# Attention with its loops over groups and heads written out, and constant waits

**Profiler page.** The page is one execution under the profiler, slowest core; times in us unless marked ns, Lnnn a source line. Parts: engine busy times, 40 slices in busy tenths (PEclk is TensorE's granted clock), DMA queues, the critical chain, the costliest instruction groups (busy, mean ns, idle before and its releaser), DMA issues. The chain is left out here.

```text
span 3056.1 us, 79632 instructions
## 1 busy us (share of the span) xinstructions
PE 2858.5 (94%) x27108; PEld 2624.0 (86%) x27108; DVE 1978.2 (65%) x4248; ACT 1610.8 (53%) x3444; POOL 1262.4 (41%) x1539
## 2 busy tenths in 40 slices
PE   6999987999998998999999899889899999999999
PEld 6999986777777777777777777779899999999999
DVE  7633226888888888888888888867444344444443
ACT  4433226888887887888788788834211111111110
POOL 3200007777776776777777777455000000000000
PEclk9999997999999999999999999999999999999999
DMA  4568673122121221212212211068511014311001
GB/s 157 183 205 258 198 235 101 41 53 65 35 64 39 55 60 34 65 49 45 65 35 60 57 38 49 24 222 284 181 47 47 31 46 146 117 46 46 31 32 47
DMA packets 274783, 274.72 MB, mean 90 GB/s; under 512 B 98240, under 2 KB 247232, under 8 KB 274432
## 3 DMA queue, kind: packets, MB, share of 16 engines
q1 hardware_dynamic: 265232, 229.99, 25.7%
q0 software_dynamic: 9328, 41.29, 4.3%
HBM read 172.36 MB, written 98.87 MB: 89 GB/s over the span
## 5 line engine op out<-in xcount | busy, mean ns | idle before, releaser
L806 POOL TENSOR_TENSOR pr_o<-rel 128x384 f32<-128x384 f32 x864 | 706.0, 842 | 145.4 <-DVE max L906 115.2
L916 DVE TENSOR_TENSOR pT_lo<-turn_ps,pT_hi 128x384 fp32r<-128x384 f32 x1296 | 659.6, 551 | 128.3 <-ACT pT_hi L955 128.2
L955 ACT ACTIVATE pT_hi<-turn_ps 128x384 fp32r<-128x384 f32 x1296 | 589.6, 491 | 258.4 <-PE turn_ps L859 256.8
L968 ACT ACTIVATE probs<-probs,negmax 128x768 f32<-128x768 f32 x648 | 604.4, 933 | 16.6 <-DVE negmax L921 16.6
L859 PEld LDWEIGHTS turn_ps<-ident,probs 64*128 64x128 f32 x7776 | 385.0, 140 | 191.2 <-issue 146.8
L859 PE MATMUL turn_ps<-ident,probs 64*128 64x64 f32 x7776 | 465.9, 229 | 87.4 <-DVE halves L926 63.8
L875 PE MATMUL out_ps<-pT_hi,values 64*128 64x384 f32 x2592 | 518.1, 378 | 0.1
L875 PE MATMUL out_ps<-pT_lo,values 64*128 64x384 f32 x2592 | 462.4, 334 | 0.0
L906 DVE CUSTOM_DVE_ANT_0 probs<-score_ps,pr_o 128x768 f32<-128x768 f32 x432 | 412.8, 956 | 74.6 <-PE score_ps L820 37.0
L806 POOL TENSOR_TENSOR bias<-rel 128x384 f32<-128x384 f32 x432 | 354.5, 842 | 53.6 <-DVE max L906 53.6
L1412 ACT ACTIVATE pr_o<-ml_h_ps,ml_b 128x384 f32<-128x384 f32 x96 | 55.8, 582 | 498.2 <-PE ml_h_ps L1230 498.2
(11 more groups left out here) (144 smaller groups left out, 5303.1 us busy)
## 6 DMA issues: line engine op xcount, KB each, us to landing
qk_parts<-qkv_parts SPq DMA_DIRECT2D x72, 384.0 KB, 2.8
ml_raw<-in_w_up SPq DMA_DIRECT2D x16, 1152.0 KB, 6.2
ml_raw<-in_w_down SPq DMA_DIRECT2D x16, 1152.0 KB, 5.3
rel_q<-qk_parts POOLq DMA_DIRECT2D x48, 288.0 KB, 4.7
v_parts<-qkv_parts SPq DMA_DIRECT2D x36, 384.0 KB, 3.1
queries<-qk_parts SPq DMA_DIRECT2D x72, 192.0 KB, 3.5
keys<-qk_parts SPq DMA_DIRECT2D x48, 288.0 KB, 5.5
keys<-qk_parts SPq DMA_DIRECT2D x72, 192.0 KB, 3.5
```

Of the source, the lines that this page charges most:

```text
L806: last = pool.tensor_tensor(bias[c][:, half * CH:(half + 1) * CH].rearrange("p (a h w) -> p a h w", h=BH, w=BW), rows, cols, ALU.add)
L916: v.tensor_tensor(in_token_order(pT_lo[kt % 6][:, :]), turned_half[kt % 2], in_token_order(pT_hi[kt % 6][:, :].bitcast(F32)), ALU.subtract ...
L955: act.activation(in_token_order(pT_hi[kt % 6][:, :]), turned_half[kt % 2], ACT.Copy).then_inc(hi_done, 1)
L968: act.activation(at, at, ACT.Exp, bias=nmax[tile][:, 0:1], accum_out=sums[p2][:, qt, c:c + 1]).then_inc(exped, 1)
```

**Timings so far.**

| what | value |
|---|---|
| time, median of 3 runs | 3053.92 us (3047.89 to 3057.58) |
| profiled execution | 3057.72 us, span 3056.1 us |
| TensorE matmul, busy | 2858.5 us (94%) |
| VectorE, ScalarE, GpSimd busy | 1978.2, 1610.8, 1262.4 us |
| first and last start of a score matmul (L820) | 470.7 and 1958.8 us |
| weight loads of the transposes (L859), idle before, put down to issue | 146.8 us |
| instruction DMA queue q8 | 3.23 MB |

**Reference program.**

```
attn  = (q * scale) @ k.T                        # per head: 2304 x 2304
rel_h = einsum('bhwc,hkc->bhwk', r_q, Rh)
rel_w = einsum('bhwc,wkc->bhwk', r_q, Rw)
attn  = softmax(attn + rel_h[..., :, None] + rel_w[..., None, :])
out   = attn @ v
```

**Modification.** Every engine's loop over groups, pairs of heads or heads becomes straight code for all 72 groups. The wait values become constants, and the increments between waits and what follows go in attention. The order of the work, the buffers and the arithmetic stay.

```diff
-    LOOP_FROM = 4
...
-            for g in range(LOOP_FROM):
-                group(g, g % 2)
-            with eng.Fori(LOOP_FROM // 2, GROUPS // 2) as i:
-                for p in range(2):
-                    group(2 * i + p, p)
-            for g in range(GROUPS, GROUPS + 2):
+            for g in range(GROUPS + 2):
                 group(g, g % 2)
...
                     wait(sp, biased, 9 * (g - 1))
-                    passed(sp, sp_passed)
...
-                head(0)
-                with sp.Fori(1, NH - 1) as h:
-                    head(h)
-                head(NH - 1, more=False)
+                for h in range(NH):
+                    head(h, more=h < NH - 1)
...
-                def step(g, p, s, i, head):
+                def step(g, p, s):
...
-                        wait(pe, k_in, 64 * (head + i // NCH))
+                        wait(pe, k_in, 64 * (g // NCH))
...
                             wait(pe, lo_done, TT * g2 + kt - 1)
-                            passed(pe, pe_passed)
...
-                pair_of_heads(0, 0, 2 * NCH)
-                with pe.Fori(1, NH // 2) as pair:
-                    pair_of_heads(2 * NCH * pair, 2 * pair, 2 * NCH)
-                pair_of_heads(GROUPS, NH, 2)
+                groups(pe, step)
...
                     v.wait_ge(scored, n + 1)
                     v.wait_ge(biased, n + 1)
-                    passed(v, v_passed)
```

More of the change, by code:

```diff
@@ L672, in phase_attention @@
         q_in, rel_in = front["q_in"], front["rel_in"]
-        k_in, sp_passed, v_passed = n_.sem("at_k_in"), n_.sem("at_sp_passed"), n_.sem("at_v_passed")
+        k_in = n_.sem("at_k_in")
         v_in = [n_.sem(f"at_v_in{i}") for i in range(3)]
@@ L679, in phase_attention @@
         inverted, normed, summed = n_.sem("at_inverted"), n_.sem("at_normed"), n_.sem("at_summed")
-        pe_passed = n_.sem("at_pe_passed")
         rows_in = n_.sem("at_rows_in")
@@ L840, in step @@
                         wait(pe, added, n)
-                        scores(p, qt, c, (i // NCH % 2) * TOK).then_inc(scored, 1)
+                        scores(p, qt, c, (g // NCH % 2) * TOK).then_inc(scored, 1)
                     if s == 4 and not none(g - 2):
@@ L866, in step @@
                         if u % 3 == 0:
-                            back = -((s - 12) // 9)
-                            pe.wait_ge(v_in[u // 3], 16 * (head + (i - back) // NCH) + 16)
+                            pe.wait_ge(v_in[u // 3], 16 * (g2 // NCH) + 16)
                         if u == 0:
```

**Effect.** Change in run time: -2.5%.

The changed kernel takes 2976.96 us (median of four, 2974.01 to 2980.28) against 3055.57 us: ratio 0.9748, 95% interval 0.9727 to 0.9768, 78.6 us less.

The account below looks back on a forecast made before the run. The prediction took steady attention steps to be bound by VectorE and TensorE alternating over the single score buffer. Gains of 16 to 20, 17 to 30 and some 5 us sum to about 45 us: 3010 us, range 2970 to 3038 us.

Parts of the forecast that it names:

- turns of TensorE's loop: TensorE's loop over pairs of heads in attention: four idle gaps for issue, 15.9 us in all; removing them gains 16 to 20 us.
- The ring over the score buffer: Steady attention steps: VectorE's add-and-max and TensorE's scores alternate; without increment and register arithmetic 0.04 to 0.07 us a step, 17 to 30 us.
- The prediction's limit: Steady attention steps: VectorE idles only 0.14 us in a step, the most that a step can lose.
- With the waits around the fold some 5 us: Waits around the fold in attention's groups: claimed to give some 5 us more.
- ScalarE and GpSimd lose nothing that is on the path: ScalarE's and GpSimd's queues in attention: claimed to add nothing to the gain.
- The danger named: Straight code's fetch stalls VectorE, ScalarE or TensorE half a microsecond a group: 36 us lost, about 3072 us, chance 0.06.

**Why the prediction was right in direction and range, and too small.**

The forecast was 45 us less, 3010 us, with 2970 to 3038 us as its range. The time fell by 78.6 us, to 2976.96 us. The terms of the sum come to 38 to 55 us, so to 2999 to 3016 us; the measured time lies outside that, and the range held because it was drawn wider than its terms. (Steps of a group are counted from 0 to 8. At the fold, steps 3 to 5, TensorE sums the halves of a group's output in a buffer that its transposes also use, so the engines wait for each other in a row.)

**The main cause is the separating increments.** With all of them put back and everything else written out with constants, the kernel takes 3034.59 us against 2976.96: 58 of the 78.6 us. Writing out the loops is worth the other 18 to 21 us. VectorE's increments alone cost 21 us, TensorE's alone 45 us. But 25 of the 58 us are stalls that TensorE has only in straight code with its increments in it; the kernel before has none beside the turns of TensorE's loop. Counted from the kernel before, by the medians of its groups, the 74 us that the trace accounts for are some 34 us of increments in every group and in the first steps, 22 us of turns of TensorE's loop and 18 us of the loops' other queue work, register waits among it. Taking away the increments alone and leaving the loops was not tried.

**The ring over the score buffer: it fits the kernel before, and its gain was mis-sized.** The prediction said that add-and-max and scores free each other in turn, and took 0.04 to 0.07 us from each of six steady steps, 17 to 30 us. The steady step fell from 2.04 to 1.95 or 1.96 us in four steps of nine and to 1.93 in a fifth, 0.45 us together, 32 us over 70 groups. The step at the change of group stayed at 2.04; with TensorE's loop put back it is 1.95, and why is not known. With VectorE's increment alone put back the steady step is 2.01, with its register waits as well 2.04: both halves are shown, 0.05 and 0.03 us.

What the increment is worth between scores and add-and-max is seen in the first dozen steps, where VectorE has no low halves to write. From the end of the scores to the add-and-max there are 0.22 us before and 0.04 us after, 0.18 us from an instruction of 50 ns (with VectorE's increment alone put back it is 0.23). First the kernel before, then the changed one:

```profile
473.27 1.33 PE L820 MATMUL score_ps<-keys,queries 64*128 64x384 f32 x6 [1.25 <-DVE max L906]
...
474.82 0.96 DVE L906 CUSTOM_DVE_ANT_0 probs<-score_ps,bias 128x768 f32<-128x768 f32 x1 [1.61 <-PE score_ps L820]
```

```profile
463.66 1.33 PE L807 MATMUL score_ps<-keys,queries 64*128 64x384 f32 x6 [1.06 <-DVE max L882]
...
465.03 0.96 DVE L882 CUSTOM_DVE_ANT_0 probs<-score_ps,bias 128x768 f32<-128x768 f32 x1 [1.43 <-PE score_ps L807]
```

In the steady steps of the kernel before the same 0.22 us stand there, as a ring would have it. In the changed kernel there are 0.14 us, more than the 0.04 that the scores alone ask for, and the add-and-max starts 0.05 us behind VectorE's low halves. So now VectorE's own work holds the step, and only half of the 0.18 us is gained. The prediction's limit, the 0.14 us of VectorE's idle time in a step, was right for these steps.

**The turns of TensorE's loop: right.** The prediction took 16 to 20 us; the four turns are worth 22 us by the groups they fall in, with the slower group behind each. The branch itself is in the trace of the kernel before (line 885 is the loop over pairs of heads; ns as least, median and most):

```profile
L885 PEldq COMPARE_BRANCH  x5: 83/4452/5021, 954.6 to 1959.7; - x5
```

But the turns don't go for nothing: with TensorE's increments kept, straight code took 3022.1 us and the loop 3016.53.

**"With the waits around the fold some 5 us": the term that failed most.** Step 5, behind the fold, fell from 2.41 to 2.12 us, 0.29 x 70 = 20 us; with steps 3 and 4, which grew by 0.05 us together, 17 us net. There TensorE is last and everybody waits for its transposes, so nothing hides its queue: with TensorE's increments alone put back step 5 is 2.21 us, with its register waits as well 2.31. The prediction has no term for TensorE's increments at all. In the steady steps TensorE waits some 0.18 us for VectorE, which swallows two increments of 51 ns: with them put back the steady step stays at 1.95 to 1.96 us.

**"ScalarE and GpSimd lose nothing that is on the path": not borne out.** With the loops of ScalarE, GpSimd and SyncE back the kernel took 2987.96 us, 11 us more. Steps 3 and 4 grew by 0.12 us together; there ScalarE's blocks wait 1.30 us for the transposes instead of 1.23, and VectorE 1.19 instead of 1.11. Which of the three engines it is was not tried alone.

**The danger named, that straight code stalls in its fetch, did not come, but it is real.** The changed kernel has no gap over 1.3 us in TensorE's weight loads between 480 us and the last groups, though the second instruction queue, q14, moved 98 packets instead of 26. With TensorE's increments put back it has some ten such gaps, up to 4.25 us, 32 us in all, and nine of them end 1.2 to 1.6 us behind a packet of the instruction queue.

The engines put back one by one cost 37 (VectorE), 40 (TensorE) and 11 us, 88 together and so 9 more than the whole; that part of each delay is hidden where another is already there would explain it, but was not shown. What stays open is why code comes late for TensorE when increments ahead of the transposes hold its waits; the last section has what is shown.

**What to carry to other kernels.**

An instruction that only counts, put between a wait and the work, costs little by its 50 ns and much by its place: ahead of the add-and-max, which every step waits for, VectorE's cost 21 us, and TensorE's, carrying waits, cost 45 us where the same number behind the work cost nothing that could be measured. Look for such instructions at the steps where an engine is last, not at the average step; a serial stretch like the fold shows the queue time of every engine in it. Writing out a loop pays by the waits that it lets the instructions carry themselves, and by the increments that go with it, more than by its turns (some 52 against 22 us here, counted from the kernel before).

**What the runs showed of the hardware.**

The place of a wait in TensorE's queue matters more than the instruction. 1296 increments that held the waits of the transposes cost 45 us; as many, without a wait, behind the products cost 1.8 us, inside the spread of the runs. The Trainium skill, Perfetto Trace Analysis, section "Per-engine timelines", says that an instruction of the sequencer alone keeps it until its semaphores are there, while a TensorE instruction is pushed into a wait queue and the sequencer goes on. The two runs agree with that; no run shows the queue itself.

Late code is seen by the place of its packets. With TensorE's increments ahead of its transposes, TensorE stood still up to 4.25 us, and nine of ten such gaps end 1.2 to 1.6 us behind the end of a 16 KB packet of the instruction queue; without the key loads, which fill the DMA engines at some of them, some 20 of 32 us of stalls went. The Trainium skill, Runtime: NRT & Kernel Launch, section "Instruction fetch mechanics", says that code comes in blocks of 16 KiB over a DMA queue of its own and that a taken branch out of the fetched window waits for such a block. The packets' size agrees, and so do the 4.45 us of TensorE's loop branch. With as many increments behind the products, such a packet also fell among loads that kept the DMA engines full (108%), without a gap. That the code comes late only where increments hold the waits fits a queue that has run less far ahead; it was not measured.

A stall is dearer than its length. The group with the gap of 4.25 us took 25.8 us, 5.8 more than the median group. The granted clock was 1.00 ahead of the 4 us in which TensorE stood still and 0.57 on average in the 6 us behind them, so mostly the lower level, 1.2 GHz.
